# A post-norm transformer megakernel on eight cores: norm roots by log and exp on ScalarE, attention denominators from one matmul

## The chip, the cores and the metric

The kernel runs as one program on the 8 cores of one Trainium2 chip. Each core computes on its own, without messages to another. The time is the device time of the slowest core, in microseconds (us), median over runs.

## What is computed

The input is x of 4 sequences with 512 tokens of 128 features. The reference is a chain of four blocks, each followed by a residual sum and a layer norm over the features:

```
x = LN(x + pooled_attention(LN_affine(x)))
x = LN(x + clip(scale * (x @ sign(W)) + bias))
x = LN(x + transformer(x))
x = LN(x + expert_choice_moe(x))
```

Everything is float32. The third block is a transformer of 4 layers with 16 heads of 8 features and a causal linear attention. With f(x) = elu(x) + 1, q = f(x Wq + bq), k = f(x Wk + bk) and v = x Wv + bv, each token's result of a head is

```
out[t] = sum_{s<=t} (q[t].k[s]) v[s] / (sum_{s<=t} q[t].k[s] + 1e-6)
x = LN1(x + out @ Wo + bo);   x = LN2(x + gelu(x @ W1 + b1) @ W2 + b2)
```

and an outer norm ends the block. The fourth block sends the tokens to 8 experts, each of which takes the 128 tokens with the greatest gates and weighs its output by the gate. A layer norm needs 1/sqrt(var + 1e-5), the root of this text. Each attention output needs one reciprocal of a denominator for each head and token.

## The kernel before

**Staging.** Each pair of cores takes one sequence; both compute the first three blocks for all of it, and each does its own half of the last block. The 512 tokens are 2 groups of T = 256. One layer of one group is a unit u; there are UNITS = 8, in the order layer 0 group 0, layer 0 group 1, and so on. The engines are programmed by hand, each with its own loop over u, and semaphores order them. There are no queues but the engines' own order: an instruction that waits holds all that stands behind it on its engine. All loads are issued by SyncE at the start (L295 and on).

The loops run over u = 0 to UNITS, and a pass works on two units: the attention of unit u and the MLP (the two feed-forward products with a GELU) of unit u − 1. In this text "the first unit" is u = 0, "the second" u = 1. The second differs from the rest, since its keys' and queries' exponentials are already done at the end of pass 0.

**TensorE** in pass u (L589 and on): key, value and query projections (L396, L407, L401), filler products that keep its clock (`keep_clock`, L332), keys to token order, z1 of unit u − 1 to feature order (L492), the chunk states (L423), the MLP's first product (L503), half of the scores (L435), the denominators (L443), the MLP's second product (L513), the other scores, the attention sums from earlier chunks (L464), `spread_denominators` (L451), the attention sums within a chunk (L474), one filler, z2 of unit u − 1 to feature order (L522) and the output product (L483).

**ScalarE** in pass u (from L805): exponentials of keys and queries (L755, L759), four copies `v_blk` (L774), keys (L768), x1T with the norm's scale and shift (L763), four copies `queries_j` (L780), a load of the GELU table (L825), four GELUs (L785), a load of the log and exp table (L829), `widen_denominators` (L791), `denominators_to_features` (L797) and xT, the features of the next layer (L801).

**VectorE** in pass u (from L1119): residual sum and statistics of the first norm of unit u − 1 (L1061, L883, L886), bias of the values (L1004), the key map (L990, L992), z1 (L891), the query map, the running sum of keys (L1017), masked keys (L1011), prefix of the states (L1023 to L1030), eight copies of values (L288), the mask of the first scores (L1037), `invert_denominators` (L1048, L1050), residual sum and statistics of the second norm of unit u − 1 (L1073), the mask of the other scores, z2 (L891) and the division (L1055).

**GpSimd** before the loop: constants, then the sums of bias rows of all layers into `shift_1` and `shift_2` (L1290, L1291). In pass u: the root of the first norm of u − 1 (`rstd1`, L1341 sum and L1343 power of −0.5), the residual of the MLP (L1323, L1326), part of the masked keys (L1300), the product of queries and key sums (L1318), eight copies of values (L288), in the first two passes two residual sums (L1296, L1368), the root of the second norm of u − 1 (`rstd2`) and the residual of the next layer (L1332, L1335). After the loop it does the roots of the outer norms (`final_rstd`) and of the last norm (L1412, L1414).

**Denominators.** The product of queries and running key sums lies as features x tokens. Four matmuls with `of_head` sum it over the 8 features of each head into tokens x heads; VectorE adds 1e-6 and takes the reciprocal; ScalarE repeats each value 8 times; TensorE turns the result back to features x tokens; ScalarE copies it out of PSUM for the division:

```
act.activation(inv_wide[:, u % 2].rearrange("p t (h e) -> p (t h) e", e=HD),
               inv_den[:, u % 2].unsqueeze(2).broadcast_to([128, NT * HEADS, HD]), ACT.Copy)
mm = pe.transpose(invT_ps[:, t * 128:(t + 1) * 128], inv_wide[:, u % 2, t, :], ident[:, :])
act.activation(inv_T[:, :], invT_ps, ACT.Copy).then_inc(s_iT, 1)
```

**ScalarE's roots.** The first two blocks already take their roots on ScalarE, by `rstd` (L677, L679): an Ln with the bias 1e-5, a wait for its own result, and an Exp with the scale −0.5.

Of the kernel before, what the change touches and what calls it, by code (L numbers as in the profile page):

```python
# [13 lines left out]
G = 2  # L14
T = S // G
NT = T // 128
# [22 lines left out]
def build(nc, a, out):  # L39
# [6 lines left out]
    with ctx:  # L46
# [16 lines left out]
        of_head = sb("of_head", [128, HEADS])  # L63
        ln_eps = sb("ln_eps", [128, NT])
# [56 lines left out]
        den = sb("den", [128, 2, NT * HEADS])  # L121
        inv_den = sb("inv_den", [128, 2, NT * HEADS])
        inv_wide = sb("inv_wide", [128, 2, NT, 128])
# [66 lines left out]
        v_ps, kv_ps, den_ps = banks[2][:, 0:T], banks[2][:, T:2 * T], banks[2][:, 0:NT * HEADS]  # L190
        invT_ps = v_ps
# [23 lines left out]
        def over_tiles(row):  # L215
# [30 lines left out]
        pe_q, pe_k, pe_v, pe_kT, pe_kv, pe_s, pe_den, pe_iT, pe_o, pe_wo, pe_z1T, pe_h, pe_y2, pe_z2T = (  # L246
            sem(n) for n in ("pe_q", "pe_k", "pe_v", "pe_kT", "pe_kv", "pe_s", "pe_den", "pe_iT", "pe_o", "pe_wo",
# [4 lines left out]
        s_kv, s_kc, s_st, s_ks, s_qk, s_p, s_den, s_inv, s_iw, s_iT, s_att = (  # L252
            sem(n) for n in ("s_kv", "s_kc", "s_st", "s_ks", "s_qk", "s_p", "s_den", "s_inv", "s_iw", "s_iT", "s_att"))
# [64 lines left out]
        def _(pe):  # L318
# [120 lines left out]
            def denominators(u):  # L439
                pe.wait_ge(s_qk, u + 1)  # L440
                pe.wait_ge(s_kv, u + 1)
                for t in range(NT):
                    mm = pe.matmul(den_ps[:, t * HEADS:(t + 1) * HEADS], qk_sum[:, u % 2, t * 128:(t + 1) * 128],  # L443
                                   of_head[:, :], start=True, stop=True)
                mm.then_inc(pe_den, 1)

            def spread_denominators(u):

                pe.wait_ge(s_iw, u + 1)
                for t in range(NT):  # L450
                    mm = pe.transpose(invT_ps[:, t * 128:(t + 1) * 128], inv_wide[:, u % 2, t, :], ident[:, :])  # L451
                mm.then_inc(pe_iT, 1)
# [136 lines left out]
            for u in range(UNITS + 1):  # L589
# [38 lines left out]
                if u < UNITS:  # L628
# [4 lines left out]
                    spread_denominators(u)  # L633
# [39 lines left out]
        def _(act):  # L673
# [114 lines left out]
            def widen_denominators(u):  # L788

                act.wait_ge(s_inv, u + 1)  # L790
                act.activation(inv_wide[:, u % 2].rearrange("p t (h e) -> p (t h) e", e=HD),  # L791
                               inv_den[:, u % 2].unsqueeze(2).broadcast_to([128, NT * HEADS, HD]), ACT.Copy)\
                    .then_inc(s_iw, 1)

            def denominators_to_features(u):
                act.wait_ge(pe_iT, u + 1)
                act.activation(inv_T[:, :], invT_ps, ACT.Copy).then_inc(s_iT, 1)  # L797
# [72 lines left out]

            act.wait_ge(m_wt, 1)
            for e in range(E):
                if e == 0:
                    act.wait_ge(pe_d, ITEMS - 2)
                if e == E - 2:
                    act.wait_ge(pe_d, ITEMS)
                act.activation(weighed[:, e, :], y_ps(E + e), ACT.Identity, scale=w_tok[:, 1, e:e + 1]).then_inc(a_w, 1)

        @block.vector
        def _(dve):  # L880
# [164 lines left out]
            def invert_denominators(u):  # L1045
                p = u % 2
                dve.wait_ge(pe_den, u + 1)
# [412 lines left out]
```

## Time and profile before

| what | us |
|---|---|
| median of 3 runs | 200.43 (198.65, 200.43, 200.52) |
| span of the profiled execution, slowest core | 197.2 |
| spans of the eight cores | 194.2 to 197.2 |
| the profiled execution's own time | not printed; its span stands for it |
| busy: TensorE, VectorE, ScalarE, GpSimd | 167.9, 152.0, 110.1, 92.2 |
| chain that ended last: TensorE, ScalarE, VectorE, GpSimd | 40%, 25%, 24%, 3% |

The span runs from a core's first to its last instruction. Busy times overlap, since the engines work beside each other. The chain that ended last is followed back from the last instruction, at each step to what released it. In the timelines each row is a start, a length, an engine, a line, an operation with its tiles and, in brackets, the time that the engine stood idle before it and what released it; neighbours of one form are merged, and the last operation of a row may overlap the next row a little, as the engines pipeline.

### The profile page before, as it was taken

What the parts mean: (1) busy time and instruction counts of PE and PEld (TensorE: products, weight loads), DVE (VectorE), ACT (ScalarE), POOL (GpSimd) and SP (SyncE); (2) the same over time, 40 slices, a digit from 0 to 9 for tenths busy, and PEclk for the clock granted to TensorE, in tenths of its full rate; (3) what the DMA queues carried; (4) which work ended last, traced back from release to release, by engine and by line L of the source; (5) the groups of instructions that cost most, each with busy time, mean ns of one, the idle gap of its engine ahead of it and who ended that gap; (6) DMA issues with size and microseconds to landing.
All of it is one profiled execution on the core that took longest, in us unless ns stands there. A gap on an engine that the chain in (4) does not pass through costs nothing.

```text
span 197.2 us, 5427 instructions; the slowest of 8 cores (194.2 to 197.2 us)
## 1 busy us (share of the span) xinstructions
PE 167.9 (85%) x2142; PEld 148.1 (75%) x2142; DVE 152.0 (77%) x474; ACT 110.1 (56%) x229; POOL 92.2 (47%) x205
## 2 busy tenths in 40 slices
PE   6464389698998898898898898898899999999992
PEld 6242257587986886886886886886888899999891
DVE  2587837977779969969969969969979473899962
ACT  3363246337928928928938937937923446543240
POOL 7981401814866546546546546746616434100032
PEclk9998557979999999999999999999999999999968
DMA  3998999900000000000000000000000000000000
GB/s 79 249 265 248 299 277 338 261 9 0 3 3 0 0 5 3 0 3 0 3 3 0 0 3 5 3 3 0 3 3 0 3 2 0 3 0 0 3 0 27
DMA packets 7849, 10.40 MB, mean 53 GB/s; under 512 B 1168, under 2 KB 4624, under 8 KB 7696
## 3 DMA queue, kind: packets, MB, share of 16 engines
q1 hardware_dynamic: 7824, 10.06, 17.8%
q8 instruction: 17, 0.28, 0.6%
q14 instruction: 8, 0.07, 0.1%
HBM read 9.93 MB, written 0.13 MB: 51 GB/s over the span
## 4 chain that ended last, share of the span: by engine, by line
PE 40%; ACT 25%; DVE 24%; issue 3%; POOL 3%; DMA 2%; SPq 1%; POOLq 0%; DVEq 0%
PE bank L513 8%; ACT v_blk L774 6%; ACT queries_j L780 6%; PE bank L435 5%; PE bank L464 4%; ACT L825 4%; DVE q_exp L1189 4%; DVE top_half L1186 3%; PE bank L396 3%; PE bank L474 3%; ACT hidden L785 3%; DVE bn L883 2%; DMA x_in<-in_x 2%; PE bank L332 2%; POOL rs L1343 2%
## 5 line engine op out<-in xcount | busy, mean ns | idle before, releaser
L332 PE MATMUL bank<-ident 128*128 128x128 f32 x172 | 26.7, 300 | 1.5 <-POOL ident L1254 1.5
L332 PEld LDWEIGHTS bank<-ident 128*128 128x128 f32 x172 | 24.5, 211 | 2.6 <-POOL ident L1254 1.5
L1341 POOL TENSOR_TENSOR lv<-mv,ln_eps 128x2 f32<-128x2 f32 x20 | 4.0, 198 | 36.4 <-DVE mv L886 36.4
L288 POOL COPY values_g<-v_tm 32x64 f32<-32x64 f32 x64 | 17.2, 268 | 5.1 <-POOL qk_sum L1318 1.7
L513 PE MATMUL bank<-w,hidden 128*128 128x128 f32 x128 | 16.6, 281 | 3.3 <-ACT hidden L785 3.3
L435 PE MATMUL bank<-queries_j,keys_g 128*128 128x128 f32 x128 | 17.9, 285 | 0.7 <-ACT xT L723 0.6
L513 PEld LDWEIGHTS bank<-w,hidden 128*128 128x128 f32 x128 | 15.0, 192 | 4.3 <-ACT hidden L785 4.3
L562 PE MATMUL bank<-we,hidden 128*128 128x128 f32 x128 | 18.1, 290 | 0.0
L435 PEld LDWEIGHTS bank<-queries_j,keys_g 128*128 128x128 f32 x128 | 16.5, 198 | 1.6 <-issue 1.1
L862 ACT ACTIVATE hidden<-bank 128x512 f32<-128x512 f32 x16 | 9.5, 597 | 14.0 <-PE bank L555 14.0
L555 PE MATMUL bank<-ownT,we 128*128 128x128 f32 x128 | 16.7, 276 | 0.0
L562 PEld LDWEIGHTS bank<-we,hidden 128*128 128x128 f32 x128 | 16.6, 204 | 0.0
L288 DVE COPY values_g<-v_tm 32x64 f32<-32x64 f32 x64 | 14.5, 227 | 2.0
L503 PE MATMUL bank<-x1T,w 128*128 128x256 f32 x64 | 15.9, 392 | 0.0
L555 PEld LDWEIGHTS bank<-ownT,we 128*128 128x128 f32 x128 | 15.4, 192 | 0.0
L1343 POOL TENSOR_TENSOR rs<-lv,minus_half 128x2 f32<-128x2 f32 x20 | 14.1, 703 | 1.6
L1011 DVE TENSOR_SCALAR keys_g<-kT,same_g 128x256 f32<-128x256 f32 x24 | 14.0, 638 | 0.0
L780 ACT ACTIVATE queries_j<-qT 32x256 f32<-32x256 f32 x32 | 13.1, 410 | 1.5 <-DVE qT L999 0.9
L503 PEld LDWEIGHTS bank<-x1T,w 128*128 128x128 f32 x64 | 11.5, 189 | 3.0 <-ACT x1T L763 1.5
L774 ACT ACTIVATE v_blk<-v_tm 32x256 f32<-32x256 f32 x32 | 13.1, 410 | 0.6
L785 ACT ACTIVATE hidden<-bank,cols_l 128x256 f32<-128x256 f32 x32 | 12.7, 474 | 0.1
L891 DVE TENSOR_SCALAR z<-y,mv,rs 128x128 f32<-128x128 f32 x28 | 8.4, 342 | 4.2 <-POOL rs L1343 4.2
(196 smaller groups left out, 381.7 us busy)
## 6 DMA issues: line engine op xcount, KB each, us to landing
we<-in_we SPq DMA_DIRECT2D x1, 2048.0 KB, 9.2
rows_l<-in_rows_l SPq DMA_DIRECT2D x1, 1792.0 KB, 14.3
w<-in_w SPq DMA_DIRECT2D x1, 1024.0 KB, 15.8
w_qkv<-in_w_qkv SPq DMA_DIRECT2D x1, 768.0 KB, 8.4
x_in<-in_x SPq DMA_DIRECT2D x2, 128.0 KB, 3.6
w<-in_w SPq DMA_DIRECT2D x1, 256.0 KB, 4.6
w_o<-in_w_o SPq DMA_DIRECT2D x1, 256.0 KB, 13.8
rows<-in_rows SPq DMA_DIRECT2D x1, 192.0 KB, 12.1
```

Source lines behind the costliest of these rows:

```text
L288: return eng.tensor_copy(dst[:, :, r, :, g, :], src[:, :, :, g, :])
L332: pe.matmul(banks[bank][:, 0:128], ident[:, :], ident[:, :], start=True, stop=True)
L435: mm = pe.matmul(s_ps[i][:, k * 128:(k + 1) * 128], keys_g[:, u % 2, n, :, :], queries_j[:, u % 2, n, :, :], start=True, stop=True)
L503: mm = pe.matmul(h_ps[f], w_1[:, layer(u), f * 128:(f + 1) * 128], x1T[:, u % 2], start=True, stop=True)
L513: mm = pe.matmul(y2_ps[:, t * 128:(t + 1) * 128], hidden[:, u % 2, f, t * 128:(t + 1) * 128], w_2[:, layer(u), f, :], start=(f == 0 and t ...
L555: mm = pe.matmul(u_ps[i % 3][:, f * 128:(f + 1) * 128], we_1[:, e, f * 128:(f + 1) * 128], ownT[:, g, :], start=True, stop=True)
L562: mm = pe.matmul(y_ps(i), h_e[:, i % 4, f * 128:(f + 1) * 128], we_2[:, i % E, f, :], start=(f == 0), stop=(f == NF - 1))
L774: act.activation(v_blk[q, u % 2, :, r, :], v_tm[q, u % 2], ACT.Copy).then_inc(s_vb, 1)
L780: act.activation(queries_j[q, u % 2, :, j, :], qT[q, u % 2].rearrange("p (n c) -> p n c", c=C), ACT.Copy).then_inc(s_qj, 1)
L785: act.activation(hidden[:, u % 2, f], h_ps[f], ACT.Gelu, bias=cols_l[:, layer(u), 6 + f:7 + f])\
L1011: dve.tensor_scalar(keys_g[:, u % 2, :, g, :], kT[:, u % 2].rearrange("p (n c) -> p n c", c=C), same_g[:, g:g + 1], None, ALU.mult).then_i ...
L1343: pool.tensor_tensor(rs, lv, minus_half[:, :], ALU.pow).then_inc(s_rs, 1)
```

## The change

- Denominators: `same_head`, a 128 x 128 matrix of 8 x 8 blocks of ones, is built by one GpSimd copy from `of_head`. One matmul with it sums over each head's features and leaves the sum on each of them, as features x tokens. ScalarE takes Ln with the bias 1e-6 (`att_eps`) and Exp with the scale −1. VectorE's pair, the widening copy, the transposes and the copy out of PSUM are gone.
- Roots: `rstd1(u − 1)` stands on ScalarE between the exponentials of keys and queries of pass u; in pass 1, where these are not there, it stands ahead of the four copies of queries. `rstd2(u − 1)` stands behind the denominators and ahead of xT, for the first seven units. The outer norm's first root of the first group and the last norm's two roots (`rstd4`) are on ScalarE too; the first `rstd4` stands ahead of the last two weighed tiles, behind a new load of the log and exp table. The other roots of the end stay on GpSimd.
- Bias rows: GpSimd's two sums move out of the front. Each stands behind the two residual sums of pass 0 and of pass 1.

```diff
+            def invert_denominators(u):
+                act.wait_ge(pe_den, u + 1)
+                act.activation(log_den[:, :], den_ps, ACT.Ln, bias=att_eps[:, 0:1]).then_inc(s_ld, 1)
+                if u:
+                    act.wait_ge(s_att, u)
+                act.wait_ge(s_ld, u + 1)
+                act.activation(inv_T[:, :], log_den[:, :], ACT.Exp, scale=-1.0).then_inc(s_iT, 1)
...
+                pe.matmul(den_ps, same_head[:, :, :].rearrange("p h e -> p (h e)"), qk_sum[:, u % 2], start=True,
+                          stop=True).then_inc(pe_den, 1)
...
             for u in range(UNITS + 1):
                 if u < UNITS and u != 1:
                     exp_keys(u)
+                if u:
+                    rstd1(u - 1)
+                if u < UNITS and u != 1:
                     exp_queries(u)
+                if u == UNITS:
+                    rstd(mv0[:, 0, :, 1], lv0[:, 0], rs0[:, 0], f_mv, NT, f_lv, f_rs, 1)
                 if u == 1:
                     for j in range(4):
                         spread_queries(u, j)
...
                 if u < UNITS:
-                    widen_denominators(u)
+                    invert_denominators(u)
                     if u == 0:
                         exp_keys(1)
-                    denominators_to_features(u)
-                    if u == 0:
                         exp_queries(1)
+                if 1 <= u < UNITS:
+                    rstd2(u - 1)
...
+            act.preload_act_table_set(LN_EXP)
             act.wait_ge(m_wt, 1)
             for e in range(E):
                 if e == 0:
                     act.wait_ge(pe_d, ITEMS - 2)
                 if e == E - 2:
+                    rstd4(0)
                     act.wait_ge(pe_d, ITEMS)
                 act.activation(weighed[:, e, :], y_ps(E + e), ACT.Identity, scale=w_tok[:, 1, e:e + 1]).then_inc(a_w, 1)
+            rstd4(1)
...
-            pool.wait_ge(ld_a, 48)
-            pool.wait_ge(ld_r0, 16)
-            pool.tensor_tensor(shift_1[:, :, :], rows_l[:, :, 2, :], rows_l[:, :, 3, :], ALU.add).then_inc(s_shift, 1)
-            pool.tensor_tensor(shift_2[:, :, :], rows_l[:, :, 5, :], rows_l[:, :, 6, :], ALU.add).then_inc(s_shift, 1)
...
                 if u:
-                    rstd1(u - 1)
                     residual1(u - 1)
...
                     pool.tensor_tensor(x2b[:, u], x2[:, u], over_tiles(rows0[:, 2, :]), ALU.add).then_inc(s_x2b, 1)
+                    sum_rows(u)
...
-                if u:
-                    rstd2(u - 1)
...
-            rstd1(UNITS - 1)
-            final_rstd(0)
             residual1(UNITS - 1)
             final_rstd(1)
```

## Rows read from the trace of the kernel before

**Rows 1.** Spans of the cores, with the mean granted clock.

```profile
core 4: 197.2 us, clock 0.944
```

**Rows 2.** Chain that ended last, a middle unit: start, us, what.

```profile
104.80 0.47 ACT q_exp L759
...
109.52 1.28 ACT L825
...
115.77 0.37 PE bank L451 x2
```

**Rows 3.** Timeline of VectorE, the same unit, 102 to 119.5 us.

```profile
104.02 0.30 DVE L886 BATCH_NORM_AGGREGATE mv<-bn 128x2 f32<-128x6 f32 x2
...
105.05 0.48 DVE L992 SCALAR_TENSOR_TENSOR kT<-bank,bias_one,k_min 128x256 f32<-128x256 f32 x1
...
110.77 1.87 DVE L288 COPY values_g<-v_tm 32x64 f32<-32x64 f32 x8
...
114.88 0.66 DVE L1037 TENSOR_TENSOR probs<-bank,causal 128x512 f32<-128x512 f32 x1
116.11 0.60 DVE L891 TENSOR_SCALAR z<-y,mv,rs 128x128 f32<-128x128 f32 x2 [0.58 <-POOL rs L1343]
```

**Rows 4.** Timeline of VectorE ahead of the units, 0 to 36 us.

```profile
13.27 0.69 DVE L929 TENSOR_TENSOR_SCAN hidden<-ones,hidden 128x256 f32<-128x256 f32 x1
13.99 0.42 DVE L933 TENSOR_TENSOR hidden<-hidden,keys_g 128x256 f32<-128x256 f32 x1
...
19.00 1.70 DVE L929 TENSOR_TENSOR_SCAN hidden<-ones,hidden 128x256 f32<-128x256 f32 x1
20.74 1.30 DVE L933 TENSOR_TENSOR hidden<-hidden,keys_g 128x256 f32<-128x256 f32 x1
```

**Rows 5.** Timeline of GpSimd ahead of the units.

```profile
18.89 1.26 POOL L1290 TENSOR_TENSOR shift<-rows_l 128x512 f32<-128x512 f32 x1 [5.02 <-DMA rows<-in_rows]
```

**Rows 6.** Timeline of ScalarE, the middle unit, from the first table load.

```profile
110.82 1.57 ACT L785 ACTIVATE hidden<-bank,cols_l 128x256 f32<-128x256 f32 x4
112.40 1.28 ACT L829 ACT_TABLE_LOAD   x1
```

**Rows 7.** Timeline of ScalarE in the first block: a root, and what follows it.

```profile
7.64 0.29 ACT L677 ACTIVATE lv<-mv,ln_eps 128x2 f32<-128x2 f32 x1 [1.08 <-DVE mv L886]
7.97 0.20 ACT L679 ACTIVATE rs<-lv 128x2 f32<-128x2 f32 x1
8.08 0.46 ACT L695 ACTIVATE keys_g<-bank,cols 128x256 f32<-128x256 f32 x1
```

**Rows 8.** Timeline of ScalarE, second unit, 36 to 75 us.

```profile
45.34 1.73 ACT L780 ACTIVATE queries_j<-qT 32x256 f32<-32x256 f32 x4 [0.88 <-DVE qT L999]
```

**Rows 9.** Timeline of VectorE, second unit.

```profile
46.07 0.30 DVE L886 BATCH_NORM_AGGREGATE mv<-bn 128x2 f32<-128x6 f32 x2
```

**Rows 10.** Timeline of VectorE, first unit, 38.1 to 38.4 us: one copy.

```profile
38.38 0.62 DVE L288 COPY values_g<-v_tm 32x64 f32<-32x64 f32 x1
```

**Rows 11.** Timeline of GpSimd, first unit: the residual sum beside it.

```profile
38.16 0.79 POOL L1296 TENSOR_TENSOR res<-x,rows 128x256 f32<-128x256 f32 x1
```

**Rows 12.** Timeline of VectorE on core 7, 17 to 24 us.

```profile
22.83 0.41 DVE L940 TENSOR_TENSOR y_a<-bank,x_in 128x256 f32<-128x256 f32 x1
```

**Rows 13.** Timeline of VectorE after the units, 140 to 197.5 us.

```profile
151.01 1.60 DVE L1112 SCALAR_TENSOR_TENSOR y_a<-x_in,rs,x2b 128x128 f32<-128x128 f32 x2 [0.32 <-POOL rs L1343]
```

**Rows 14.** Timeline of ScalarE at the end.

```profile
191.66 0.63 ACT L877 ACTIVATE probs<-bank,w_tok 128x128 f32<-128x128 f32 x2 [1.36 <-PE bank L562]
```

**Rows 15.** Timeline of GpSimd at the end.

```profile
193.97 0.20 POOL L1412 TENSOR_TENSOR lv<-mv,ln_eps 128x1 f32<-128x1 f32 x1 [1.40 <-DVE mv L1241]
194.25 0.56 POOL L1414 TENSOR_TENSOR rs<-lv,minus_half 128x1 f32<-128x1 f32 x1
```

**Rows 16.** Busy time by windows: us, PE, PEld, DVE, ACT, POOL, granted clock, DMA, GB/s.

```profile
36.00:37.00 1.00, 0.44 (x2) 0.20 (x2) 0.96 (x3) 0.35 (x1) 0.83 (x3) 1.00 1.05 303
...
40.00:41.00 1.00, 1.00 (x4) 0.52 (x3) 0.96 (x3) 0.00 (x0) 0.00 (x0) 0.50 0.00 0
```

More of the change, by code:

```diff
@@ L251, in build @@
                              "s_kp", "s_qj", "s_ktm"))
-        s_kv, s_kc, s_st, s_ks, s_qk, s_p, s_den, s_inv, s_iw, s_iT, s_att = (
-            sem(n) for n in ("s_kv", "s_kc", "s_st", "s_ks", "s_qk", "s_p", "s_den", "s_inv", "s_iw", "s_iT", "s_att"))
+        s_kv, s_kc, s_st, s_ks, s_qk, s_p, s_ld, s_iT, s_att = (
+            sem(n) for n in ("s_kv", "s_kc", "s_st", "s_ks", "s_qk", "s_p", "s_ld", "s_iT", "s_att"))
         s_y1, s_bn1, s_mv1, s_lv1, s_rs1, s_z1, s_x1T, s_h = (
@@ L441, in denominators @@
                 pe.wait_ge(s_kv, u + 1)
[L442 to L452, printed above, removed]
+                pe.matmul(den_ps, same_head[:, :, :].rearrange("p h e -> p (h e)"), qk_sum[:, u % 2], start=True,
+                          stop=True).then_inc(pe_den, 1)
             def attend_before(u):
@@ L786, in gelu, with rstd1, rstd2 @@
                     .then_inc(s_h, 1)
[L788 to L797, printed above, removed]
+            def invert_denominators(u):
[5 more added lines that the diff above has]
+                act.activation(inv_T[:, :], log_den[:, :], ACT.Exp, scale=-1.0).then_inc(s_iT, 1)
+            def rstd1(u):
+                rstd(mv1[:, u % 2, :, 1], lv1[:, u % 2], rs1[:, u % 2], s_mv1, NT * (u + 1), s_lv1, s_rs1, u + 1)
+            def rstd2(u):
+                rstd(mv2[:, u % 2, :, 1], lv2[:, u % 2], rs2[:, u % 2], s_mv2, NT * (u + 1), s_lv2, s_rs2, u + 1)
             def norm2_to_features(u):
@@ L868, in _, with rstd4 @@
                             .then_inc(a_rows, 1)
+            def rstd4(g):
+                rstd(mv4[:, g, 1:2], lv4[:, g:g + 1], rs4[:, g:g + 1], e_mv, g + 1, e_lv, e_rs, g + 1)
+            act.preload_act_table_set(LN_EXP)
             act.wait_ge(m_wt, 1)
@@ L1043, in spread_last_values @@
                     spread_values(dve, u, 2 + k // 4, k % 4).then_inc(s_vd, 1)
-            def invert_denominators(u):
-                p = u % 2
-                dve.wait_ge(pe_den, u + 1)
-                dve.tensor_scalar(den[:, p], den_ps, ATT_EPS, None, ALU.add).then_inc(s_den, 1)
-                dve.wait_ge(s_den, u + 1)
-                dve.reciprocal(inv_den[:, p], den[:, p]).then_inc(s_inv, 1)
             def divide(u):
@@ L1252, in _ @@
             pool.memset(minus_half[:, :], -0.5).then_inc(c_set, 1)
-            pool.wait_ge(c_set, 3)
+            pool.memset(att_eps[:, :], ATT_EPS).then_inc(c_set, 1)
+            pool.wait_ge(c_set, 4)
             pool.affine_select(out=ident[:, :], in_=ones[:, :], compare_op=ALU.is_equal, fill=0.0, base=0,
@@ L1409, in _ @@
                 pool.tensor_tensor(own_b[:, 1], own_b[:, 1], weighed[:, e, :], ALU.add).then_inc(g_own, 1)
-            for g in range(G):
-                pool.wait_ge(e_mv, g + 1)
-                pool.tensor_tensor(lv4[:, g:g + 1], mv4[:, g, 1:2], ln_eps[:, 0:1], ALU.add).then_inc(e_lv, 1)
-                pool.wait_ge(e_lv, g + 1)
-                pool.tensor_tensor(rs4[:, g:g + 1], lv4[:, g:g + 1], minus_half[:, 0:1], ALU.pow).then_inc(e_rs, 1)
 def kernel(**inputs):
```

31 lines of the change are left out of this document (18 added, 13 removed).

## The prediction

> **What bounds the kernel now.** I read the spans of the cores first, then the chain of waits, then each engine's timeline in one middle unit, in the first 55 us and at the end. The slowest core spans 197.2 us [rows 1]. The runs shown have a median of 200.43 us; the page prints no separate time of the profiled execution, so I take 200.43 − 197.2 = 3.2 us as what lies around the span and add every change of the span to 200.43.
>
> No single engine bounds the middle units. The chain goes through ScalarE from the queries' exponential (start 104.80) to the table load at 109.52 and the first GELUs, then through TensorE, where the two transposes of the widened reciprocals (L451) stand on it with 0.37 us [rows 2]. GpSimd's root is not on it for the first norm: VectorE is at the key map until 105.05 + 0.48 = 105.53, so z1 could not start before then anyway [rows 3]. For the second norm, VectorE stands idle 0.58 us for GpSimd's root before z2 at 116.11 [rows 3], but that wait ends off the chain. Ahead of the units the chain is on VectorE: the scan and the product of the second group take 1.70 and 1.30 us, the same operations of the first group 0.69 and 0.42 [rows 4], and beside the slow ones GpSimd sums the bias rows [rows 5].
>
> **The denominators, eight units.** VectorE's sum and reciprocal, ScalarE's widening copy and plain copy and TensorE's transposes go; one 128 x 256 matmul, an Ln and an Exp come. Ln and Exp start when the table load of 112.40 ends, at 113.68 [rows 6]. The exponential of the queries out of PSUM takes 0.47 [rows 2]; twice that brings inv_T at about 114.6. VectorE divides only behind z2, a us later, so nobody waits for it. The new matmul sends 256 columns as the two transposes do, 0.37 [rows 2], in place of four small ones: 0 to 0.37 more, and I take 0.1. It runs ahead of the MLP's second product, which waits for GELUs from the third unit on, so it counts in the second unit alone.
>
> What counts is the transposes: 0.37 us a unit. For the gain to pass, z2 must come early too. Its statistics end about when the masking at 114.88 starts; the root's Ln and Exp add 0.33 + 0.2 [rows 7], so it is ready at about 115.5, and VectorE is at the mask until 114.88 + 0.66 = 115.54. So z2 moves from 116.11 to about 115.57, 0.54 earlier, more than the 0.37 that the chain moves [rows 3].
>
> **The first norm's root on ScalarE, ahead of the queries' exponential.** This is a wait on the engine that carries the chain: behind it are the exponential, four copies of values, the keys, x1T, four copies of queries, the table load and the GELUs. The statistics end at 104.02 + 0.30 = 104.32 [rows 3]. The Ln follows at about 0.04, the Exp starts 0.33 behind the Ln, and the next activation 0.11 behind the Exp [rows 7]: 104.32 + 0.04 + 0.33 + 0.11 = 104.80, just when the queries' exponential starts now [rows 2]. So it costs nothing from the fourth unit on, and about 0.1 in the third, where the first units' order still shows; −0.05 to +0.2 a unit are the bounds.
>
> The third to the seventh unit so give 5 x 0.37 − 0.1 = 1.75, the first 0.37. In the last unit VectorE's other work ahead of the division leaves about 0.15.
>
> **The second unit.** Its order differs: its key and query exponentials run in the first unit, and ScalarE's four copies of queries start at 45.34 without the first norm [rows 8]. In the changed order the first unit's root stands ahead of them, and its statistics end at 46.07 + 0.30 = 46.37 [rows 9]. With 0.48 as above the copies start at 46.85, 1.5 us later, and all that follows on ScalarE with them, down to the states' matmuls and x1T. The removed transposes return 0.37 and the new matmul takes 0.1; VectorE's removed pair returns a little more. I take 1.1.
>
> On top comes the second bias sum. With the states 1.5 later, VectorE's eight copies of values move from beside GpSimd's own copies to beside its two residual sums and the bias sum. Free, eight take 1.87, 0.23 each [rows 3]. Beside a GpSimd sum that starts at 38.16 and ends at 38.95 one copy starts at 38.38 and takes 0.62, ending when the sum does [rows 10, 11]: it loses 0.39, half of the sum's 0.79. Two residual sums and a bias sum (0.79, 0.79, 1.26 [rows 5, 11]) could hold three copies for 2.84 − 0.7 = 2.1 us at most, for nothing if they get past each other. By the row's half it is 1.4, of which I let 0.4 vanish in VectorE's later idle time: 1.0. The second unit so costs 2.1, with 1.1 and 3.2 as ends.
>
> **The bias sums out of the front.** On this core (1.70 − 0.69) + (1.30 − 0.42) = 1.89 us go [rows 4], say 1.8, as the clip behind them must still wait for ScalarE. But the time is that of the slowest core, and another core reaches the same residual at 22.83 [rows 12] after a scan that lost nothing; it gains 0.6 at its clip at most. So I count 1.2, between 0.5 and 1.8. The first sum moves behind the first unit's residual sums, beside masks that read PSUM; nothing behind it on GpSimd is due before the first norm: nothing, and 0.3 if that cover fails. The constants (one memset, one 128 x 128 copy) lie in GpSimd's set-up, some 15 us before they are due: nothing.
>
> **The end.** For the outer norm VectorE waits 0.32 for GpSimd's root before L1112 [rows 13]; two roots on ScalarE save that, of which the MLP's second half leaves about 0.2. At the very end ScalarE does rstd4(0) ahead of the last two weighed tiles, which now start at 191.66 [rows 14]: some 0.5 later, and TensorE's last sum about 0.2 later. The last root takes 0.33 + 0.2 [rows 7] instead of 0.56 and the 0.28 ahead of it [rows 15]. On balance 0.15 is gained. The one added table load lies in ScalarE's wait for the gates' weights.
>
> **Sum.** −0.37 (first unit) + 2.1 (second) − 1.75 (third to seventh) − 0.15 (last) − 1.2 (front) − 0.2 − 0.15 (end) = −1.7 us: 200.43 − 1.7 = **198.7 us**. That is 0.9% faster; about 1% is what a measurement of this kernel can tell from no change.
>
> **A rule weighed.** The new work stands right behind a table load. In the trace a load starts at 109.52 and takes 1.28 [rows 2], and the GELU behind it starts at 110.82, 0.02 after its end [rows 6]. The Trainium skill, "ScalarE: Activation LUTs", section "What ACT_TABLE_LOAD costs", puts a drain of about 1.38 us to each load, 2.66 us for a switch. The trace does not agree with it; by the page the sum would be some 3 us dearer.
>
> **Rivals.**
> *A late ScalarE behind the load (slower).* Place: the four activations behind the load that ends at 113.68. If the first of them starts x later, the root is ready and z2 starts at 113.68 + x + 0.47 + 0.47 + 0.33 + 0.2 = 115.15 + x. Up to x = 0.4 nothing changes. From x = 1.0 z2 starts no earlier than now and the unit's gain is gone. Say x = 1.28, as if the load's own time came a second time: z2 is at 116.43, 0.32 later than now; through division, output product and the next statistics, for which the queries' exponential now waits, about 0.2 of it comes back each unit. Five units turn from −1.75 to +1.0: 198.7 + 2.75 = 201.5. For it: the changed order ties the next exponential to z2. Against it: the 0.02 [rows 2, 6]. Chance 0.06.
>
> *A light second unit.* VectorE's copies get past GpSimd's sums and the front gives all of its 1.8: 1.0 and 0.6 more, 197.1; with one of them alone 197.7 to 198.1. For it: this core, one of the slowest, has the stretched scan. Chance 0.29, at 197.5.
>
> *A dear second unit, or no front.* TensorE stands idle some 1.5 us longer before the scores of the second unit. On this core it was busy for 0.44 of the us from 36 to 37, and its granted clock was 0.50, 1.2 GHz, from 40 to 41 [rows 16]. If the clock falls like that in the second unit, the products behind x1T take up to twice as long, 0.4 to 1.6 us, partly beside VectorE's delay. Or the slowest core is one whose front the sums never touched: 1.2 less. Either gives 199.9 to 200.3. Chance 0.20.
>
> *It does not do what it says*, in part: the first norm's root was hidden on GpSimd, so moving it repays nothing by itself. That is in the sum, and with the transposes kept as well it would be 200.43 + 2.1 − 1.2 − 0.35 = 201.0; nothing speaks for that.
>
> **Numbers.** Forecast 0.45 (its own range 198.1 to 199.5), light 0.29, dear 0.20, late ScalarE 0.06. The bounds of 1% lie at 198.4 and 202.4. Faster: the light case and a quarter of the forecast, 0.41. Slower: half of the late case and the worst of the dear one, 0.05. Within 1%: 0.54. The range for 8 in 10 leaves out most of the late case and the outer parts of the light and dear ones: 196.9 to 200.8.
>
> **What would show it.** Right: the middle units' period falls by about 0.37; the queries' exponential starts no later behind the statistics than 0.5; no idle time before z2; the second unit's copies of queries begin about 0.5 behind the first norm's statistics; the second group's scan takes 0.7 on every core. Wrong: a gap before the queries' exponential in the middle units (0.3 there takes the whole gain away), a first activation far behind the table load, or a second unit no longer than before.

## The result, and the profile after

| | median, us | ratio to before, 95% interval |
|---|---|---|
| before (4 runs) | 200.48 | |
| after (4 runs) | 197.26 (196.69 to 197.78) | 0.9867 [0.9819, 0.9916] |
| after, 6 runs on another chip | 197.10 | 0.9871 [0.9830, 0.9913] |

The changed kernel is 1.3% faster. The spans of its eight cores (from the view of the cores; compare [rows 1]):

```profile
core 1: 192.8 us, clock 0.965
core 2: 196.0 us, clock 0.944
core 5: 194.9 us, clock 0.954
```

The next table subtracts starts of the same instructions in the timelines. All cores agree within 0.05 us unless it says otherwise.

| stretch | before | after |
|---|---|---|
| to the second group's residual that ends the front, slowest core | 23.70 | 22.07 |
| first unit's copies of queries to the second unit's | 10.51; three cores, their TensorE at 1.2 GHz for some 3 us of it, 11.1 to 11.3 | 12.20 |
| from there to the first xT | 12.68 | 13.36; core 2 13.69 |
| xT to xT, five units | 14.81 and 14.94 in turn | 14.45 and 14.57 in turn; once 15.36 on core 2 |
| last xT to the last unit's x1T | 18.79 | 18.36 |
| from there to the logits' maximum | 15.24 | 14.86 |
| from there to the end, slowest core | 30.9 | 30.7 |

On core 2 TensorE's granted clock fell to 1.2 GHz at about 57.9 us for 3.4 us, which is its 13.69 and its 15.36.

**Middle units, as forecast.** ScalarE of core 2 from 104.5 to 116.1 us:

```profile
104.50 0.47 ACT L745 ACTIVATE k_exp<-bank,cols_l 128x256 f32<-128x256 f32 x1 [0.79 <-PE bank L396]
104.94 0.30 ACT L667 ACTIVATE lv<-mv,ln_eps 128x2 f32<-128x2 f32 x1
105.27 0.20 ACT L669 ACTIVATE rs<-lv 128x2 f32<-128x2 f32 x1
105.38 0.47 ACT L749 ACTIVATE q_exp<-bank,cols_l 128x256 f32<-128x256 f32 x1
...
111.39 1.57 ACT L775 ACTIVATE hidden<-bank,cols_l 128x256 f32<-128x256 f32 x4
112.98 1.28 ACT L828 ACT_TABLE_LOAD   x1
114.27 0.47 ACT L781 ACTIVATE log_den<-bank,att_eps 128x256 f32<-128x256 f32 x1
114.84 0.42 ACT L785 ACTIVATE inv_T<-log_den 128x256 f32<-128x256 f32 x1
115.57 0.29 ACT L667 ACTIVATE lv<-mv,ln_eps 128x2 f32<-128x2 f32 x1 [0.31 <-DVE mv L891]
115.89 0.20 ACT L669 ACTIVATE rs<-lv 128x2 f32<-128x2 f32 x1
```

The root's Ln and Exp fill the place between the two exponentials, and the queries' exponential starts 2.24 us behind xT, 2.23 before. The Ln of the denominators starts 0.01 after its table load (112.98 + 1.28 = 114.26). So the rival of a late ScalarE is out: z2 starts at 116.13 with no idle time, where [rows 3] show 0.58.

**The first two units, dearer than forecast.** ScalarE of core 2, then its TensorE, then a piece of the chain that ended last:

```profile
44.64 0.30 ACT L667 ACTIVATE lv<-mv,ln_eps 128x2 f32<-128x2 f32 x1 [2.13 <-DVE mv L891]
44.97 0.20 ACT L669 ACTIVATE rs<-lv 128x2 f32<-128x2 f32 x1
45.08 1.71 ACT L770 ACTIVATE queries_j<-qT 32x256 f32<-32x256 f32 x4
```

```profile
40.40 0.96 PE L465 MATMUL bank<-probs,values_g 128*32 128x32 f32 x64 [0.72 <-DVE probs L1042]
...
57.30 0.46 PE L465 MATMUL bank<-probs,values_g 128*32 128x32 f32 x32 [1.03 <-DVE probs L1042]
```

```profile
36.99 0.62 DVE values_g L288
37.61 0.03 issue
37.65 0.65 DVE values_g L288
38.30 0.03 issue
38.33 1.20 DVE values_g L288
39.53 0.03 issue
39.56 1.29 DVE probs L1042 x2
```

The second unit's copies of queries wait for the root, as forecast: the statistics end at 44.60 and the copies start at 45.08, 0.48 later. New is TensorE's wait for VectorE's mask, 0.72 in the first unit and 1.03 in the second. In the first it comes from the copies of values on the chain. GpSimd's timeline shows what stands beside them:

```profile
36.77 0.79 POOL L1298 TENSOR_TENSOR res<-x,rows 128x256 f32<-128x256 f32 x1
37.52 0.72 POOL L1368 TENSOR_TENSOR x2b<-x,rows 128x256 f32<-128x256 f32 x1
38.21 1.26 POOL L1290 TENSOR_TENSOR shift<-rows_l 128x512 f32<-128x512 f32 x1
```

Each of three copies starts beside one of these and ends about 0.06 after it: 37.61, 38.30 and 39.53, against 37.56, 38.24 and 39.47. One copy gets in between two GpSimd instructions, and the copy beside the bias sum takes 1.20 in place of 0.23 [rows 3].

### The profile page after: what moved, and what is told of

Read it like the earlier page. It is cut to its first block, busy times and chain, and to the rows that moved or that the text cites. A ratio compares the mean times of both kernels' runs of the same rounds, so it can differ in the third digit from the quotient of the medians.

```text
span 196.0 us, 5371 instructions; the slowest of 8 cores (192.8 to 196.0 us)
## 1 busy us (share of the span) xinstructions
PE 167.1 (85%) x2110; PEld 147.4 (75%) x2110; DVE 148.5 (76%) x458; ACT 120.3 (61%) x266; POOL 76.2 (39%) x171
## 4 chain that ended last, share of the span: by engine, by line
PE 31%; DVE 30%; ACT 29%; issue 4%; DMA 2%; POOL 1%; SPq 1%; DVEq 0%
PE bank L504 7%; ACT v_blk L764 6%; ACT queries_j L770 6%; ACT L824 5%; DVE q_exp L1186 4%; PE bank L332 4%; DVE top_half L1183 4%; ACT hidden L775 3%; DVE values_g L288 3%; PE bank L396 3%; DVE bn L888 3%; PE bank L455 3%; DMA x_in<-in_x 2%; PE bank L435 2%; PE bank L553 2%
## 5 line engine op out<-in xcount | busy, mean ns | idle before, releaser
L332 PE MATMUL bank<-ident 128*128 128x128 f32 x172 | 27.5, 306 | 1.5 <-POOL ident L1252 1.5
L332 PEld LDWEIGHTS bank<-ident 128*128 128x128 f32 x172 | 25.2, 217 | 2.6 <-POOL ident L1252 1.5
L435 PE MATMUL bank<-queries_j,keys_g 128*128 128x128 f32 x128 | 17.0, 276 | 2.3 <-ACT queries_j L770 1.8
L288 DVE COPY values_g<-v_tm 32x64 f32<-32x64 f32 x64 | 17.2, 269 | 2.0
L667 ACT ACTIVATE lv<-mv,ln_eps 128x2 f32<-128x2 f32 (+1 forms) x24 | 7.1, 295 | 19.0 <-DVE mv L891 16.2
L435 PEld LDWEIGHTS bank<-queries_j,keys_g 128*128 128x128 f32 x128 | 15.9, 191 | 3.2 <-issue 2.7
L1325 POOL TENSOR_TENSOR res<-z,rows_l 128x256 f32<-128x256 f32 x8 | 6.4, 801 | 29.4 <-DVE z L896 29.4
L1335 POOL TENSOR_TENSOR res<-z,rows_l 128x256 f32<-128x256 f32 x6 | 4.4, 728 | 25.0 <-DVE z L896 25.0
L494 PEld LDWEIGHTS bank<-x1T,w 128*128 128x128 f32 x64 | 11.5, 189 | 3.0 <-ACT x1T L753 1.5
L764 ACT ACTIVATE v_blk<-v_tm 32x256 f32<-32x256 f32 x32 | 13.1, 410 | 0.6
L770 ACT ACTIVATE queries_j<-qT 32x256 f32<-32x256 f32 x32 | 13.1, 410 | 0.6
L775 ACT ACTIVATE hidden<-bank,cols_l 128x256 f32<-128x256 f32 x32 | 12.7, 474 | 0.1
## 6 DMA issues: line engine op xcount, KB each, us to landing
rows_l<-in_rows_l SPq DMA_DIRECT2D x1, 1792.0 KB, 13.2
```

Of the source, the lines that this page charges most:

```text
L288: return eng.tensor_copy(dst[:, :, r, :, g, :], src[:, :, :, g, :])
L332: pe.matmul(banks[bank][:, 0:128], ident[:, :], ident[:, :], start=True, stop=True)
L435: mm = pe.matmul(s_ps[i][:, k * 128:(k + 1) * 128], keys_g[:, u % 2, n, :, :], queries_j[:, u % 2, n, :, :], start=True, stop=True)
L494: mm = pe.matmul(h_ps[f], w_1[:, layer(u), f * 128:(f + 1) * 128], x1T[:, u % 2], start=True, stop=True)
L764: act.activation(v_blk[q, u % 2, :, r, :], v_tm[q, u % 2], ACT.Copy).then_inc(s_vb, 1)
L770: act.activation(queries_j[q, u % 2, :, j, :], qT[q, u % 2].rearrange("p (n c) -> p n c", c=C), ACT.Copy).then_inc(s_qj, 1)
```

## The experiments

Ratios are to the kernel before on the same chip, with 95% intervals. "The first stretch" is from the first unit's copies of queries to the second unit's, "the second stretch" from there to the first xT: 12.20 and 13.36 in the changed kernel, 10.51 and 12.68 before.

### What the new denominators are worth

**The denominators alone.** The kernel before with `invert_denominators` on ScalarE and the one matmul; roots and sums as before.

```diff
-                    spread_denominators(u)
-                widen_denominators(u)
+                invert_denominators(u)
-                    denominators_to_features(u)
```

> The kernel before, with the denominators alone changed (one matmul with blocks of ones, Ln and Exp on ScalarE); the roots stay on GpSimd and the bias sums in the front. Theory A (the prediction: for the gain to pass, z2 must come early too, and it waits 0.58 us for GpSimd's root): z2 still waits for GpSimd, the middle units stay at 14.81 us or lose at most 0.15 of it, and only the first units get 0.37 shorter each: 199.7 to 200.2 us. Rival B (the transposes alone were the bound, and z2 has slack): 0.37 in each of seven units: 197.8 to 198.2 us, and the middle units at 14.45.

Measured: 196.26 us, 0.9815 [0.9784, 0.9845]; stretches 9.68 and 12.26 (up to 12.56 on two cores), then 14.56 or 14.57 each (the last 14.50), 18.56, 15.24. Theory A fell; theory B's 14.45 was not quite reached, but the total is 1.5 below its own. VectorE still waits 0.58 for GpSimd's root before z2, and the units got 0.25 and 0.37 shorter all the same (VectorE, then TensorE, core 3):

```profile
113.09 0.66 DVE L1023 TENSOR_TENSOR probs<-bank,causal 128x512 f32<-128x512 f32 x1
114.33 0.60 DVE L877 TENSOR_SCALAR z<-y,mv,rs 128x128 f32<-128x128 f32 x2 [0.58 <-POOL rs L1324]
```

```profile
113.92 0.76 PE L465 MATMUL bank<-probs,values_g 128*32 128x32 f32 x64
114.61 0.49 PE L332 MATMUL bank<-ident 128*128 128x128 f32 x2
114.94 0.38 PE L513 MATMUL bank<-ident,z 128*128 128x128 f32 x2
```

TensorE turns z2 at 114.94 right behind its own filler, with no wait: both tiles of z2 are done at 114.33 + 0.60 = 114.93, just in time. In the kernel before they were done at 116.71 [rows 3], and TensorE of the same core turned them only at 117.09:

```profile
117.09 0.38 PE L522 MATMUL bank<-ident,z 128*128 128x128 f32 x2
```

So z2 had 0.38 to spare there (0.25 in every other unit), and its first tile, which TensorE turns first, some 0.26 more: enough for the 0.37 of the transposes. And the first stretch fell by 0.83, not by 0.37. There VectorE carries the chain to the second unit's queries in both kernels. In the kernel before (core 3, VectorE, then ScalarE) its sum and reciprocal take from 40.76 to the second mask at 41.24, 0.48, and it waits 0.30 for the second unit's exponential of keys, which stands behind the widening copy on ScalarE:

```profile
40.76 0.18 DVE L1048 TENSOR_SCALAR den<-bank 128x32 f32<-128x32 f32 x1
40.97 0.35 DVE L1050 RECIPROCAL inv_den<-den 128x32 f32<-128x32 f32 x1
41.24 0.63 DVE L1037 TENSOR_TENSOR probs<-bank,causal 128x512 f32<-128x512 f32 x1
42.17 0.29 DVE L990 TENSOR_SCALAR k_min<-k_exp 128x256 f32<-128x256 f32 x1 [0.30 <-ACT k_exp L755]
```

```profile
41.36 0.42 ACT L791 ACTIVATE inv_wide<-inv_den 128x256 f32<-128x256 f32 x1 [4.11 <-DVE inv_den L1050]
41.68 0.46 ACT L755 ACTIVATE k_exp<-bank,cols_l 128x256 f32<-128x256 f32 x1
```

With the new denominators (core 3 again) both are gone: the key map follows the masks at once.

```profile
40.58 1.29 DVE L1023 TENSOR_TENSOR probs<-bank,causal 128x512 f32<-128x512 f32 x2
41.79 0.28 DVE L976 TENSOR_SCALAR k_min<-k_exp 128x256 f32<-128x256 f32 x1
```

The two make 0.78 of the 0.83. The stretches together are some 3.0 shorter, of 3.8 between the medians. Some of the rest lies in TensorE's clock: in its last products it stayed up on four cores of this execution and on one of the kernel before.

**The transposes put back.** Two transposes of the identity at the old place in the changed kernel, their result unused.

```diff
                     attend_before(u)
+                    pe.wait_ge(s_ld, u + 1)
+                    for t in range(NT):
+                        pe.transpose(den_ps[:, t * 128:(t + 1) * 128], ident[:, :], ident[:, :])
                     attend_within(u)
```

> The changed kernel with two 128 x 128 transposes of the identity put back where the widened reciprocals were turned; nobody reads their result. Theory A (the transposes on TensorE's in-order queue are what the middle units lost, 0.37 each): the middle units go from 14.45 and 14.57 back to 14.82 and 14.94, the first unit 0.37 longer, in all some +2.5: 199.6 to 200.0 us. Rival B (VectorE's sum and reciprocal and ScalarE's copies were the path, the transposes only lay on it by chance): the middle units grow by 0.1 at most: 197.3 to 197.9 us.

Measured: 199.67 us, 0.9999 [0.9971, 1.0026]; middle units 14.82 and 14.94, to 0.01 the old ones; first two stretches 12.20 and 13.36, unchanged. So in the middle units the whole gain goes by TensorE's 0.37, and the last unit (18.73, 0.37 longer) says the same. In the first two units of the changed kernel the transposes cost nothing: there the matmuls behind wait for VectorE's masks, as the 0.72 shows.

### Where the first two units lost time

**The root behind the copies of queries.**

```diff
-                if u:
+                if u > 1:
                     rstd1(u - 1)
...
                 if u == 1:
                     for j in range(4):
                         spread_queries(u, j)
+                    rstd1(u - 1)
```

> The changed kernel, with one step moved: in the second unit the first norm's root of the first unit stands behind the four copies of queries, not ahead of them. Changed kernel: 197.3 us, 12.20 us from the first unit's copies of queries to the second unit's, 13.36 from there to the second unit's xT. Theory A (the order of ScalarE in the second unit costs, as predicted, some 1.1): the copies start about 1.5 earlier (10.7), the root's 0.45 comes back behind them (13.8), net about -1.05: 196.2 us. Rival B (VectorE's copies of values, held by GpSimd, set the end of the second unit anyway): the copies start 1.5 earlier, but xT comes at most 0.3 earlier: 197.0 to 197.3 us.

Measured: 194.57 us, 0.9734 [0.9702, 0.9766]; stretches 10.69 and 12.6 to 12.8. The copies came 1.51 earlier, as both theories said; but then the second stretch fell by 0.54 to 0.76 where A had it grow by 0.45, so both theories were too slow. VectorE's eight copies of values (core 2) start at 49.69 and take 2.08, in place of 3.72 in the changed kernel; GpSimd's sums start only behind its own copies:

```profile
49.69 2.08 DVE L288 COPY values_g<-v_tm 32x64 f32<-32x64 f32 x8
```

```profile
49.05 2.66 POOL L288 COPY values_g<-v_tm 32x64 f32<-32x64 f32 x8 [0.22 <-POOL qk_sum L1321]
51.80 0.74 POOL L1299 TENSOR_TENSOR res<-x,rows 128x256 f32<-128x256 f32 x1
```

**The sums back in the front.**

```diff
+            sum_rows(0)
+            sum_rows(1)
...
-                    sum_rows(u)
```

> The changed kernel with GpSimd's two sums of bias rows back in the front, as in the kernel before. Theory A (the sums stretch whatever VectorE does beside them, wherever they stand): the scan of the second group is back at up to 1.70 and the second group's residual at the end of the front comes 1.2 to 1.6 later on the slowest core; in return the first unit's eight copies of values fall from 3.71 to about 2.7 and the second unit's from 3.72 to about 2.7, and both units together get 1.0 to 1.7 shorter. Net 0 +- 0.4: 196.9 to 197.7 us. Rival B (the copies of values are held by GpSimd's residual sums and by GpSimd's own copies, the bias sums add nothing): units as in the changed kernel, 198.5 to 198.9 us.

Measured: 198.84 us, 0.9929 [0.9898, 0.9960]; stretches 11.19 and, on four cores, 12.35 to 12.52; the eight copies take 2.70 and 2.53 to 2.73. On these cores both units got 1.9 to 2.0 shorter, more than A had, so B's reason is out; but the time rose into B's range. The scan is at 1.63 on one core, the front ends at up to 24.32, and on the other four cores the second stretch is 13.55 to 15.10, with the clock down in it on each of them. By the windows of core 2 (TensorE's busy time is the second number, the granted clock PEclk):

```profile
core 2: us, PE busy (x) PEld busy (x) DVE busy (x) ACT busy (x) POOL busy (x), PEclk, DMA share, GB/s
...
46.00:48.00 2.00, 1.00 (x9) 1.03 (x10) 0.53 (x1) 1.90 (x5) 1.86 (x3) 1.00 0.00 0
48.00:50.00 2.00, 1.27 (x20) 0.70 (x17) 0.00 (x0) 1.91 (x5) 1.53 (x6) 0.59 0.02 4
50.00:52.00 2.00, 2.00 (x9) 1.57 (x6) 1.68 (x4) 0.91 (x1) 1.74 (x5) 0.50 0.00 0
```

TensorE of core 2 ran at 1.2 GHz from 48.3 to 55.2, and its stretch is 2.7 longer than on cores whose clock stayed up. Core 4, whose copies of queries start within 0.1 us of core 2's and whose TensorE was busy for 1.08 from 46 to 48, stayed at 2.4 GHz. The place of the fall is the dear rival's; why one core falls and another not stays open.

**The sums in VectorE's gap.**

```diff
+            pool.wait_ge(d_z, NT * (2 * G + 1))
+            sum_rows(0)
+            sum_rows(1)
```

> The changed kernel with GpSimd's two sums of bias rows in a third place: behind the first statistics of the second block's norm, where VectorE stands idle for some 2.4 us, ahead of GpSimd's residuals for the units. Theory A (a sum costs what VectorE does beside it): the front stays as in the changed kernel (scan 0.75), both first units get shorter together by 0.7 to 1.7 as in sums_front: 195.6 to 196.6 us. Rival B (the sums add nothing in the units): 197.0 to 197.5 us. Rival C (the sums delay GpSimd's residuals there, which the first unit waits for): 197.5 us or more.

Measured: 195.25 us, 0.9750 [0.9715, 0.9786]; stretches 11.19 and 12.26 to 12.5 (11.60 on one core, and 15.03 on one whose clock fell), scan 0.75 on all cores. That is A, though both units together got 1.9 to 2.1 shorter, more than its 1.7. The two sums take 2.49 from 25.57 on, while VectorE waits 2.42 for ScalarE (core 4, GpSimd, then VectorE):

```profile
25.57 2.49 POOL L1290 TENSOR_TENSOR shift<-rows_l 128x512 f32<-128x512 f32 x2 [11.42 <-DVE x L896]
```

```profile
27.81 0.40 DVE L954 TENSOR_SCALAR ffn<-ffn 128x256 f32<-128x256 f32 x1 [2.42 <-ACT ffn L708]
```

**The sums cut in four,** each piece waiting for the one before.

```diff
+                for l in range(L):
+                    if k or l:
+                        pool.wait_ge(s_shift, L * k + l)
+                    pool.tensor_tensor((shift_1, shift_2)[k][:, l, :], rows_l[:, l, 2 + 3 * k, :],
+                                       rows_l[:, l, 3 + 3 * k, :], ALU.add).then_inc(s_shift, 1)
```

> The changed kernel with each of GpSimd's two moved sums cut into four, one for each layer, with a wait for the piece before between them. Theory A (VectorE's copy is held until the GpSimd instruction beside it ends, and gets in where GpSimd waits for a semaphore): the copies of values fall from 3.71 to 3.0 to 3.3 in the first unit and by as much in the second, the first two units together get 0.5 to 1.0 shorter: 196.3 to 196.8 us. Rival B (VectorE loses in proportion to what GpSimd reads and writes, in whatever pieces): both units within 0.2 of 12.20 and 13.36, 197.0 to 197.6 us.

Measured: 196.38 us, 0.9854 [0.9808, 0.9899], with the changed kernel at 197.10 beside it; stretches 11.55 and 12.7 to 13.0 (15.04 on a core whose clock fell). The eight copies take 2.9 and 3.0 to 3.4, though GpSimd's sum now takes 2.05 in place of 1.26. The stretches are 0.65 and 0.35 to 0.65 shorter, which rules B out; A had 0.5 to 1.0 for both together, so its direction held and its size was low. The totals lie too near each other to add to it. The changed kernel beside it:

> The changed kernel itself, as the reference on this chip for the two runs beside it: 197.0 to 197.6 us, 12.20 and 13.36 us in the first two units, 14.45 and 14.57 in the middle ones.

Measured: 197.10 us, 0.9871 [0.9830, 0.9913]; stretches 12.20 and 13.36, middle units 14.45 and 14.57; one core again has 13.67 and 15.40, with its clock down from 57.9 to 61.4.

**The moved sums alone,** in the kernel before (the `sum_rows(u)` of the change and its waits, nothing else).

> The kernel before with one part of the change alone: GpSimd's sums of bias rows moved from the front to behind the residual sums of the first two passes. Theory A (the sums cost in the units what they saved in the front): the slowest core's front ends 1.2 to 1.6 earlier; from the first unit's copies of queries to the second's 10.5 grows to about 11.5, from there to xT 12.7 to 13.0; net -0.2 +- 0.4: 199.4 to 200.2 us. Rival B (the units only pay when the first norm's root makes the second unit late, as in the prediction, where the first sum costs nothing): 198.5 to 198.9 us.

Measured: 198.44 us, 0.9897 [0.9860, 0.9933]; stretches 11.5 to 11.8 and 13.1 to 13.2. The units pay what A said and the sums stretch no scan in the front, yet the time is 1.0% better, nearer to B, whose reason (units that pay nothing) the stretches refute. Time is that of the slowest core, and the eight spans lie closer together: over the runs the slowest is 1.6 above their mean, 1.9 in the kernel before beside it. That pattern goes through all runs: 1.8 to 2.8 with the sums in the front, 1.2 to 1.8 with the sums elsewhere. But it is only 0.3 here; the mean of the eight spans fell by 1.5. In the profiled executions the mean of the eight cores has the first copies of queries 0.9 earlier and the two stretches 1.4 longer. The logits came 0.38 earlier (14.85), with all roots on GpSimd: of that below. And the end is 1.1 shorter: seven cores go through TensorE's last products at 2.4 GHz, where one did before (from the logits' maximum to the first scaled result of the last norm it takes them 26.25, the others some 27.45). So the gain in these executions lies in the logits and, for the most part, in the clock at the end; that moving the sums keeps it up there is not shown.

**Both repairs,** order and gap.

> The changed kernel with both repairs: the bias sums in VectorE's idle gap of the second block, and the first unit's root behind the second unit's four copies of queries. Theory A (the two costs add): from the first unit's copies of queries to the second's 9.7, as with the denominators alone, from there to xT 12.3; the rest as in the changed kernel: 193.2 to 193.8 us. Rival B (the copies of values are late for another reason, GpSimd's residual sums): no better than with the order alone, 194.3 to 194.8 us.

Measured: 194.86 us, 0.9743 [0.9703, 0.9783]; stretches 9.68 (one core 10.20) and 12.6 to 13.0. The first is A to 0.02, the second 0.3 to 0.7 longer and no shorter than with the order alone. So once the order is repaired, the sums cost the second unit nothing any more. The total is not told apart from the order alone.

**The second unit's root on GpSimd,** in the kernel with both repairs.

```diff
                     for j in range(4):
                         spread_queries(u, j)
-                    rstd1(u - 1)
...
+                if u == 1:
+                    rstd(mv1[:, 0, :, 1], lv1[:, 0], rs1[:, 0], s_mv1, NT, s_lv1, s_rs1, 1)
                 if u:
                     residual1(u - 1)
```

> As the kernel with both repairs, but the first unit's root is on GpSimd, as in the kernel before; all later roots stay on ScalarE. Theory A (behind the four copies of queries the root on ScalarE is hidden): within 0.2 of the kernel with both repairs. Rival B (its 0.45 on ScalarE delays keys, x1T and the GELUs of the second unit): 0.3 to 0.45 faster than that.

Measured: 194.54 us, 0.9732 [0.9689, 0.9775]; stretches 9.68 and 12.2 to 12.5. By the stretches B: the root on ScalarE costs 0.4 in this unit, even behind the copies. In the total 0.3, within the noise.

### What the roots on ScalarE are worth later

**New denominators and the gap, all roots on GpSimd.** The same line as for the sums in the gap, in the kernel with the denominators alone.

> The kernel before with the new denominators, all roots on GpSimd, and the bias sums in VectorE's gap of the second block; beside the kernel with the root of the second unit alone on GpSimd (194.54) it tells what the roots on ScalarE are worth from the third unit on. Theory A (little: 0.12 in every second middle unit, 0.2 in the last one; 0.38 at the logits, where GpSimd's residual holds VectorE): units 9.7, 12.2, then 14.57 each, 15.24 to the logits, in all 1.0 slower than that kernel: 195.3 to 195.8 us. Rival B (the roots are worth the 0.37 that the prediction puts on z2): 196.3 us or more, middle units of 14.8.

Measured: 194.34 us, 0.9734 [0.9699, 0.9768]; stretches 9.68 and 12.25 (12.5 on two cores), then 14.57 each, 18.56, 15.24. The stretches are A's, each of them, and so all roots on ScalarE from the third unit to the logits look worth about 0.9 (0.38 of it is not theirs, see the logits below). But the total is not 1.0 slower; so they lose as much behind the logits. There the first scaled result comes after 26.25 us on five cores of this kernel and after 27.6 or more on all cores with `rstd4` on ScalarE. ScalarE, then TensorE, on core 6 of the kernel with the root on GpSimd:

```profile
184.10 1.65 ACT L881 ACTIVATE probs<-bank,w_tok 128x128 f32<-128x128 f32 x6 [1.55 <-DVE w_tok L1212]
187.17 0.29 ACT L667 ACTIVATE lv<-mv,ln_eps 128x1 f32<-128x1 f32 x1 [1.41 <-DVE mv L1238]
187.49 0.20 ACT L669 ACTIVATE rs<-lv 128x1 f32<-128x1 f32 x1
187.60 0.61 ACT L881 ACTIVATE probs<-bank,w_tok 128x128 f32<-128x128 f32 x2
```

```profile
183.78 2.05 PE L553 MATMUL bank<-we,hidden 128*128 128x128 f32 x16
185.67 0.83 PE L655 MATMUL bank<-probs,ident 128*128 128x128 f32 x6
188.00 0.49 PE L655 MATMUL bank<-probs,ident 128*128 128x128 f32 x2 [1.50 <-ACT probs L881]
```

`rstd4(0)` waits 1.41 for VectorE's statistics, the two tiles behind it wait too, and TensorE waits 1.50 for them. Where TensorE's clock falls in its last products they take up to 3.7 us, not 2.05, and hide that wait. It falls on seven cores of the kernel before and on all eight of the changed kernel.

**That root behind the two tiles,** in the kernel with the second unit's root on GpSimd.

```diff
                 if e == E - 2:
-                    rstd4(0)
                     act.wait_ge(pe_d, ITEMS)
...
+            rstd4(0)
             rstd4(1)
```

> The kernel with the bias sums in VectorE's gap and the second unit's root on GpSimd, with one more step: the root of the last norm's first half stands behind the last two weighed tiles on ScalarE, not ahead of them. Theory A (that root waits for VectorE's statistics and holds the two tiles that TensorE's last sum needs): from the logits' maximum to the first scaled result 26.0 to 26.3 us on cores whose TensorE clock stays up there, in place of 27.58 on all, and about 27.4 on cores where it falls: 193.2 to 194.2 us, against 194.54 without this step. Rival B (TensorE's last products set the end on every core): 27.4 to 27.6 on all cores, 194.3 to 194.8 us.

Measured: 193.16 us, 0.9725 [0.9675, 0.9775]; 25.91 us on the two cores whose clock stays up through these products, 27.45 on the six where it falls. A holds in kind, at 0.1 less than it had on the two cores; the total is the lowest here, but by the intervals it is not told apart from the other kernels at 0.973.

## Why the prediction was right or wrong

Forecast 198.7 (range 196.9 to 200.8), measured 197.26, 1.4 below. The 1.3% lies on the faster side of the bound of 1%, to which the text gave 0.41, and its interval reaches down to 0.8%. The signs that it gave for being right all came: the period, the exponential of queries, z2 with no idle time, the 0.48 and the scans. But several terms missed, in both directions, and that their sum stayed in the range is partly luck. Of the prediction's steps:

**Around the span: wrong.** The 3.2 us came from a median of other executions. In all runs the time is 1.7 above the slowest core's span, so the profiled execution of before was a quick one, of about 198.9. Span against span, core 4 to core 2, the change gave 197.2 − 196.0 = 1.2; medians on one chip gave 2.7 to 3.2. The forecast's −1.7 sits between.

**Third to seventh unit: right in size, wrong in one reason.** Forecast −1.75, measured −1.8 (five times 0.36 or 0.37). That the root costs nothing ahead of the queries' exponential held (2.24 against 2.23), and the transposes put back take it away again, to 0.01. But "for the gain to pass, z2 must come early too" failed: without the roots 0.25 and 0.37 still came, since z2 had 0.25 to 0.38 to spare before TensorE turned it, and its first tile 0.26 more. The roots on ScalarE add 0.12 in every second unit.

**First unit: "−0.37" and the cover of the moved sum failed.** The new denominators give 0.83 there, and not by the transposes: VectorE's pair (0.48) and its wait for an exponential that stood behind the widening copy (0.30) go, two things that the step put at nothing. And "nothing, 0.3 if that cover fails" for the first sum was 1.0 (12.20 against 11.19 with the sums in the gap): the masks that read PSUM are not what stands beside it; the copies ahead of them are.

**Second unit: right in mechanism, its contention a little low.** The copies of queries came 0.48 behind the statistics; moving the root returns 1.51, as worked out. The contention was priced at 1.0 and taking the sums away returns 1.10 in the second stretch. The step's way of coming to it, half of a sum's length for the copy, was low for the long sum: in the first unit the copy lost 0.97 of 1.26. Part of what the late order costs is this contention itself, as the prediction said: order and sums removed together return 2.9 to 3.3, one by one 2.1 to 2.3 and 1.9 to 2.1.

First and second unit together: forecast −0.37 + 2.1 = +1.7, measured (12.20 + 13.36) − (10.51 + 12.68) = +2.4.

**Front: right in size; the spread between cores was left out.** No scan was stretched any more, on any core. From the first group's residual to the second's it now takes 5.62 to 5.70 on all cores, before 5.62 to 7.45, 6.62 on average: the front gave 1.0 on average and 1.8 on the worst core, where the text took 1.2. But the time is the slowest core's. On one chip the mean of the eight spans fell by 1.8 (195.8 to 194.0), about what the text forecast, and the slowest by 2.5 (197.8 to 195.3). That closer spread, which the sum left out, is most of the miss there.

**Last unit and logits: under-sized.** −0.43 for −0.15 (0.23 of it with the denominators alone), and −0.38 for −0.2. The second was not the root: with the sums moved alone and all roots on GpSimd it came too. GpSimd's second operation for the residual has one more semaphore to wait for and starts 0.14 behind the first, 0.08 before, so that VectorE gets in: the product of the outer norm [rows 13] takes 1.07 in place of 1.60 (core 2 of that kernel). The kernel with the sums in the gap but without that wait stays at 15.24. The product:

```profile
150.76 1.07 DVE L1112 SCALAR_TENSOR_TENSOR y_a<-x_in,rs,x2b 128x128 f32<-128x128 f32 x2 [0.32 <-POOL rs L1346]
```

**The end: right only where the clock falls.** "some 0.5 later" for the last two tiles took the root's own length and left out its wait for the statistics. On a core at 2.4 GHz it costs TensorE 1.50. The changed kernel had no such core in its profiled execution.

**Rivals.** Late ScalarE: excluded by the 0.01 behind the load. This is also where the Trainium skill, "ScalarE: Activation LUTs", section "What ACT_TABLE_LOAD costs", was weighed: its drain of about 1.38 us is not in these rows either, as the load of 112.98 starts 0.02 behind the last GELU (111.39 + 1.57). Light second unit: its time of 197.1 is near the measured one by luck. The half of its reason that has copies get past the sums is refuted; the other half, 1.8 in the front, came on the worst core. Dear second unit: the clock fell on core 2 alone, at the end of the second unit, and cost 0.3 and 0.9 us in two stretches.

## What to carry to other kernels

Moving work off a busy stretch is worth what stands beside it at the new place, not whether the engine itself is free: the first two units paid 2.1 us for GpSimd's sums beside VectorE's copies, and nothing for them in a gap of 2.4 us where VectorE waited for ScalarE. An operation that waits is worth its wait on an in-order engine: `rstd1(0)` and `rstd4(0)` took 0.5 each and delayed what stood behind by 1.5 each, the second only where TensorE's clock stays up. And when a change has three parts, build each alone: here one part, the denominators, gave as much as all three (0.9815 against 0.9867, intervals that overlap).

## What the runs showed of the hardware

A VectorE copy beside a GpSimd sum is not slowed but held, to about 0.06 us after the GpSimd instruction's end; one copy passes between two of them. GpSimd's own short copies hold it far less: eight copies beside them take 2.08, free 1.87. The Trainium skill, "SBUF — State Buffer", section "SBUF: two separate sides", says of the port pair that the two engines share: a GpSimd operation, or a VectorE one in a 2-port mode (or, beside a GpSimd operation that reads SBUF, with two inputs in SBUF), takes it for the whole instruction if it starts first, and the other blocks. The rows agree (0.62, 0.65 and 1.20 for a copy of 0.23), and the cut sums use it: more GpSimd time, less delay for VectorE.

TensorE's clock costs as much as the edits here where it falls: up to 2.7 us in the second stretch with the sums in the front, some 1.2 in the last products, on some cores and not on others of the same kernel.
